# A two-layer graph kernel: prologue split anew over three engines, V's product halved, five sign buffers, 14 ring slots

### What is the reference?

```python
def _L0(h, adj, W, a):                      # graph attention
    Wh = h @ W
    a1, a2 = (a[:F_OUT, 0], a[F_OUT:, 0])
    e = (Wh @ a1)[:, None] + (Wh @ a2)[None, :]
    e = jax.nn.leaky_relu(e, negative_slope=0.2)
    scores = jnp.where(adj > 0, e, jnp.float32(NEG_INF))
    return jax.nn.elu(jax.nn.softmax(scores, axis=1) @ Wh)

def _L1(x, adj_mat, U):                     # mean over neighbours
    a = adj_mat.astype(x.dtype)
    agg = jnp.einsum('ji,jd->id', a, x)
    return jax.nn.relu(agg @ U.T / a.sum(axis=0)[:, None])

h = jnp.maximum(_layernorm(x, axis=-1), 0.0)
x = x + _L0(h, adj, W, a)
h = jnp.maximum(_layernorm(x, axis=-1), 0.0)
x = x + _L1(h, adj, U)
```

### What does the change do?

- ScalarE squares the first two quarters of x, GpSimd centres three quarters (before: two) and squares two; VectorE centres one. Of the 16 banks of Wh VectorE copies three and ScalarE 13, where it was eight each.
- The first row of s comes from four matmuls with s broadcast along the columns (before: four diagonal tiles made by GpSimd, times ones). TensorE transposes the identity 66 times near the start, with no use of the result.
- V: VectorE and GpSimd each make one of the two products of a chunk, ScalarE takes the high parts of both in one instruction, and VectorE the low parts of both in one. Before, GpSimd made the low part of its own product in two instructions.
- Five sign buffers where there were three. In odd units below 14 ScalarE makes all four signs; otherwise it makes three and VectorE one, as before.
- The ring has 14 slots instead of 15, the loads of chunks 1 to 3 come after GpSimd's squares, and strip 0's steps come later on ScalarE and VectorE; ScalarE's exponentials of alpha and beta move from unit 2 to unit 10.

The diff, cut to its core:

```diff
@@ -16,18 +16,23 @@
-SLOTS = 15
+SLOTS = 14
...
-SPARE = 7
+SPARE = 6
...
+V_UNITS = 14
+WH_ON_DVE = (0, 4, 8)
...
+WARM = 50
+WARM2 = 16
+STEPS0 = {3: 2, 5: 3, 7: 5, 8: 6, 9: 7}
...
-GB = 3
+GB = 5
...
@@ -254,50 +268,45 @@
+            def squared(g):
+                bl = slice(16 * g, 16 * g + 16)
+                pool.wait_ge(sem("i_xc_pool"), g)
+                pool.tensor_tensor(sq[:, bl, :], xs[:, bl, :], xs[:, bl, :], ALU.mult).then_inc(sem("i_sq_pool"), 1)
...
+            centred(2)
...
-            for n in range(1, B):
-                load(n)
-            pool.wait_ge(sem("i_s"), 1)
-            for b in range(B):
-                pool.tensor_scalar(diag[:, b], identf[:], s0[:, b:b + 1], 1.0, ALU.mult,
-                                   ALU.mult).then_inc(sem("i_diag"), 1)
-            def v_product(c):
+            squared(2)
+            squared(3)
+            load(1)
+            load(2)
+            load(3)
+            def v_part(c):
...
-                    pool.wait_ge(sem("v_lo2"), c - 1)
-                pool.tensor_tensor(vt[c % 2][:, 1, 0:hi - lo, :], Wh[:, lo:hi, 0:D], columns(ev2, lo, hi, D),
+                    pool.wait_ge(sem("v_lo"), c - 1)
+                pool.tensor_tensor(vt[c % 2][:, 0:hi - lo, 1], Wh[:, lo:hi, 0:D], columns(ev[:, 1, :], lo, hi, D),
...
-                if c + 1 < NV:
-                    v_product(c + 1)
-                v_low(c)
...
-                if c in (2, 3, 5, 7, 8):
-                    load({2: B, 3: B + 1, 5: B + 2, 7: B + 3, 8: B + 4}[c])
...
+                v_part(c)
+                if 2 <= c < 7:
+                    n = c + 2
...
+                    load(n)
...
@@ -457,26 +469,25 @@
-                if g % 2 == 0:
-                    need("i_mean", g + 1)
+                if g == 0:
+                    need("i_mean", 1)
...
-                if g == 0:
...
-                    dve.tensor_tensor(Wsq, Wx[0:D, 0:D], Wx[0:D, 0:D], ALU.mult).then_inc(sem("i_Wsq"), 1)
...
-            Wh_out(2)
...
-            Wh_out(4)
+            need("i_ps_UT")
+            dve.tensor_copy(UTx[0:D, 0:D], psL[0:D, 0, 0:D]).then_inc(sem("i_UT"), 1)
+            dve.tensor_copy(UTx[D:P, D:P], psL[D:P, 0, 0:D]).then_inc(sem("i_UT"), 1)
...
@@ -489,34 +500,25 @@
-            Wh_out(6)
+            Wh_out(4)
+            sum_sq(2)
...
-            sum_sq(2)
-            Wh_out(10)
...
-            need("i_ps_UT")
-            dve.tensor_copy(UTx[0:D, 0:D], psL[0:D, 0, 0:D]).then_inc(sem("i_UT"), 1)
-            dve.tensor_copy(UTx[D:P, D:P], psL[D:P, 0, 0:D]).then_inc(sem("i_UT"), 1)
-            Wh_out(12)
...
-            Wh_out(14)
...
+            need("i_Wh_act", 16 - len(WH_ON_DVE))
...
-            dve.tensor_scalar(rs2, rstd0, VMAX, None, ALU.mult).then_inc(sem("i_rs"), 1)
-            dve.tensor_scalar(rs1, rstd0, VMAX * LOW, None, ALU.mult).then_inc(sem("i_rs"), 1)
+            dve.tensor_scalar(rs, rstd0, VMAX * LOW, None, ALU.mult).then_inc(sem("i_rs"), 1)
...
-            need("i_ps_sT")
-            dve.tensor_copy(sT, psL[0:D, 0, 0:P]).then_inc(sem("i_sT"), 1)
...
@@ -540,6 +542,8 @@
+                if not dve_signs(u):
+                    return
...
@@ -591,42 +595,42 @@
+            def v_part(c):
+                lo, hi = V_CHUNKS[c]
+                if c >= 2:
+                    need("v_lo", c - 1)
+                dve.tensor_tensor(vt[c % 2][:, 0:hi - lo, 0], Wh[:, lo:hi, 0:D], columns(ev[:, 0, :], lo, hi, D),
+                                  ALU.mult).then_inc(sem("v_t"), 1)
+            def v_low(c):
+                lo, hi = V_CHUNKS[c]
+                need("v_hi", c + 1)
+                need("v_t", c + 1)
+                need("v_t2", c + 1)
+                dve.scalar_tensor_tensor(out=Vn[:, lo:hi, :, DX:DX + D], in0=Vn[:, lo:hi, :, 0:D], scalar=-LOW,
+                                         in1=vt[c % 2][:, 0:hi - lo], op0=ALU.mult,
+                                         op1=ALU.add).then_inc(sem("v_lo"), 1)
...
-            def v_part(c):
-                lo, hi = V_CHUNKS[c]
-                if c >= 2:
-                    need("v_lo1", c - 1)
-                dve.tensor_tensor(vt[c % 2][:, 0, 0:hi - lo, :], Wh[:, lo:hi, 0:D], columns(ev1, lo, hi, D),
-                                  ALU.mult).then_inc(sem("v_t1"), 1)
-            def v_low(c):
-                lo, hi = V_CHUNKS[c]
-                need("v_hi1", c + 1)
-                need("v_t1", c + 1)
-                dve.scalar_tensor_tensor(out=V[:, lo:hi, DX:DX + D], in0=V[:, lo:hi, 0:D], scalar=-LOW,
-                                         in1=vt[c % 2][:, 0, 0:hi - lo, :], op0=ALU.mult,
-                                         op1=ALU.add).then_inc(sem("v_lo1"), 1)
+            need("i_rs")
+            dve.scalar_tensor_tensor(out=ev, in0=e12, scalar=g_inv, in1=rs.unsqueeze(1).broadcast_to([P, 2, NB]),
+                                     op0=ALU.mult, op1=ALU.mult).then_inc(sem("i_ev"), 1)
+            need("i_ev")
...
+            below(0)
...
-            below(0)
-            v_part(1)
+            masks(0)
...
-            masks(0)
+            need("i_ps_sT")
+            dve.tensor_copy(sT, psA[0:D, 3, 0:P]).then_inc(sem("i_sT"), 1)
+            v_part(1)
...
@@ -636,22 +640,20 @@
...
-                if u == 0:
-                    v_part(2)
-                if u % 2 == 0 and u // 2 + 2 < NV:
-                    v_low(u // 2 + 2)
-                if u % 2 == 1 and u // 2 + 3 < NV:
-                    v_part(u // 2 + 3)
+                if u // 2 + 2 < NV:
+                    (v_low if u % 2 else v_part)(u // 2 + 2)
...
-                if u >= US:
+                if US <= u < 2 * US:
+                    post(0, STEPS0.get(u - US, -1) if u > US + 2 else -1)
+                elif u >= US:
...
-                if u == 11:
+                if u == 13:
...
-                if u == 13:
+                if u == 15:
...
@@ -688,51 +690,55 @@
             def wh_out(g):
+                if g in WH_ON_DVE:
+                    return
...
+                               psA[:, g % 2, 0:4 * (D + 2)], ACT.Copy).then_inc(sem("i_Wh_act"), 1)
...
+            need("w_landed", 48)
+            act.activation(Wsq, Wx[0:D, 0:D], ACT.Square).then_inc(sem("i_Wsq"), 1)
+            need("i_xc_dve")
+            act.activation(sq[:, 0:16, :], xs[:, 0:16, :], ACT.Square).then_inc(sem("i_sq_act"), 1)
...
+                    wh_out(2 * g - 2)
...
-                if 1 <= g < 5:
-                    q, bl = g - 1, slice(16 * (g - 1), 16 * (g - 1) + 16)
-                    need(("i_xc_dve", "i_xc_pool")[q % 2], q // 2 + 1)
-                    act.activation(sq[:, bl, :], xs[:, bl, :], ACT.Square).then_inc(sem("i_sq"), 1)
+                if g == 1:
+                    need("i_xc_pool", 1)
+                    act.activation(sq[:, 16:32, :], xs[:, 16:32, :], ACT.Square).then_inc(sem("i_sq_act"), 1)
+            wh_out(14)
...
-            def v_high(c):
-                (lo, hi), buf = V_CHUNKS[c], vt[c % 2]
-                need("v_t2", c + 1)
-                act.activation(V[:, lo:hi, VP:VP + D], buf[:, 1, 0:hi - lo, :], ACT.Copy).then_inc(sem("v_hi2"), 1)
-                need("v_t1", c + 1)
-                act.activation(V[:, lo:hi, 0:D], buf[:, 0, 0:hi - lo, :], ACT.Copy, scale=1 / LOW).then_inc(sem("v_hi1"), 1)
-            need("i_e", 2)
-            act.activation(Vk[:, :, :, D], e12, ACT.Copy, scale=VMAX).then_inc(sem("v_den_hi"), 1)
...
+            def v_high(c):
+                lo, hi = V_CHUNKS[c]
+                need("v_t", c + 1)
+                need("v_t2", c + 1)
+                act.activation(Vn[:, lo:hi, :, 0:D], vt[c % 2][:, 0:hi - lo], ACT.Copy, scale=1 / LOW).then_inc(sem("v_hi"), 1)
...
             def below(u):
...
-                    for l in range(2 - q // (PAIRS - 1) if u else 2 - 2 * q):
+                    for l in range((2 - q if u else 2 - 2 * q) if dve_signs(u) else 2):
...
@@ -765,14 +771,19 @@
...
-                if u >= US + 2:
+                if US + 2 <= u < 2 * US + 2:
+                    post(0, STEPS0.get(u - 2 - US, -1) if u > US + 4 else -1)
+                elif u >= US + 2:
...
+                below(u)
...
-                below(u)
-                if u % 2 == 1 and u // 2 + 2 < NV:
-                    v_high(u // 2 + 2)
-                if u == 2:
+                if u == 0:
+                    need("i_e", 2)
+                    act.activation(Vk[:, :, :, D], e12, ACT.Copy, scale=VMAX).then_inc(sem("v_den_hi"), 1)
+                if u >= 3 and u % 2 == 1 and u // 2 + 1 < NV:
+                    v_high(u // 2 + 1)
+                if u == 10:
...
@@ -797,8 +808,12 @@
+            for _ in range(WARM):
+                pe.transpose(pT[1][:, 0:P], ident[:], ident[:])
...
+            for _ in range(WARM2):
+                pe.transpose(pT[1][:, 0:P], ident[:], ident[:])
...
@@ -826,33 +843,40 @@
...
-                if g == 9:
+                if g == 3:
...
+            def s_first(b):
```

(123 more changed lines are left out.)

### What did one profiled run look like?

How to read it: one execution, slowest core, us unless ns; L and a number is a source line. 1 busy time by engine, 2 the same in 40 slices (tenths; PEclk the granted TensorE clock), 3 DMA queues, 4 the chain that set the end, 5 groups by cost and what they waited for, 6 DMA issues and landing times.

```text
span 889.2 us, 33437 instructions
## 1 busy us (share of the span) xinstructions
PE 860.0 (97%) x14676; PEld 852.1 (96%) x14676; DVE 697.9 (78%) x1247; ACT 560.5 (63%) x996; POOL 303.4 (34%) x595
## 2 busy tenths in 40 slices
PE   5889999999999999999999999999999999999997
PEld 4789999999999999999999999999999999999996
DVE  6879778778787878778787877778787877877676
ACT  4478886767576666767576666757666676676101
POOL 3543433233342314233241323333231423332423
PEclk9699999999999999999999999999999999999999
DMA  7999999998888896988889797988889698820133
GB/s 139 117 126 108 121 113 121 113 111 94 85 102 92 99 105 87 101 85 102 86 106 100 87 105 92 95 86 102 89 103 106 72 104 86 91 29 8 44 73 84
DMA packets 53746, 83.77 MB, mean 94 GB/s; under 512 B 10656, under 2 KB 18912, under 8 KB 53600
## 3 DMA queue, kind: packets, MB, share of 16 engines
q0 software_dynamic: 33792, 67.11, 76.8%
q1 hardware_dynamic: 18608, 13.47, 5.4%
q10 hardware_dynamic: 1200, 1.05, 0.4%
HBM read 278.73 MB, written 4.23 MB: 318 GB/s over the span
## 4 chain that ended last, share of the span: by engine, by line
PE 85%; DVE 5%; ACT 4%; issue 1%; POOL 1%; POOLq 0%; DVEq 0%; ACTq 0%
PE psA L892 47%; PE psL L914 23%; PE psT L871 11%; PE psA L914 3%; ACT below L737 2%; DVE masks L555 1%; DVE masks L559 1%; DVE below L545 1%; PE psA L955 1%; POOL p L313 1%; ACT att L748 0%; DVE sums L571 0%; PE psT L946 0%; DVE adj_ring L608 0%; ACT V L723 0%
## 5 line engine op out<-in xcount | busy, mean ns | idle before, releaser
L737 ACT ACTIVATE below<-s_rows,t_column 128x512 int8<-128x512 f32 x767 | 483.2, 719 | 62.4 <-DVE masks L555 62.1
L892 PE MATMUL psA<-V,masks 128*128 128x130 f16 x8192 | 509.0, 221 | 7.5 <-DVE masks L559 7.4
L892 PEld LDWEIGHTS psA<-V,masks 128*128 128x128 fp8e4 x8192 | 477.0, 98 | 9.0 <-issue 5.0
L914 PE MATMUL psL<-h,adj_ring 128*128 128x129 f16 x3712 | 248.3, 220 | 0.2 <-DVE sums L571 0.2
L571 DVE TENSOR_TENSOR sums<-sums,psL 128x516 f32<-128x516 f32 x216 | 149.4, 692 | 125.6 <-issue 113.3
L914 PEld LDWEIGHTS psL<-h,adj_ring 128*128 128x128 fp8e4 x3712 | 219.6, 98 | 0.6 <-issue 0.3
L555 DVE TENSOR_TENSOR masks<-psT,below 128x1024 uint16<-128x1024 uint16 x256 | 175.6, 686 | 18.9 <-ACT below L737 8.0
L559 DVE TENSOR_TENSOR masks<-psT,masks 128x1024 uint16<-128x1024 uint16 x256 | 177.1, 692 | 8.9
L871 PE MATMUL psT<-ident,adj_ring 128*128 128x128 bf16 x2048 | 157.2, 220 | 0.0
L545 DVE TENSOR_SCALAR below<-s_rows,neg_t_column 128x512 int8<-128x512 f32 x257 | 136.4, 531 | 0.3 <-ACT s_rows L728 0.3
L871 PEld LDWEIGHTS psT<-ident,adj_ring 128*128 128x128 bf16 x2048 | 126.0, 98 | 0.2
(11 more groups left out here) (132 smaller groups left out, 420.8 us busy)
## 6 DMA issues: line engine op xcount, KB each, us to landing
adj_ring<-adj POOLq DMA_DIRECT2D x64, 1024.0 KB, 13.9
s_rows<-s_dram SPq DMA_DIRECT2D x15, 256.0 KB, 6.1
xb<-x SPq DMA_DIRECT2D x16, 128.0 KB, 2.9
x_dram<-xb SPq DMA_DIRECT2D x16, 128.0 KB, 5.7
out<-adj_ring SPq DMA_DIRECT2D x8, 256.0 KB, 2.6
adj_ring<-x SPq DMA_DIRECT2D x2, 512.0 KB, 5.9
adj_ring<-x ACTq DMA_DIRECT2D x2, 512.0 KB, 6.3
adj_ring<-L_gnn_W SPq DMA_DIRECT2D x2, 16.0 KB, 4.5
```

The source lines that it names most:

```text
L737: last = act.activation(G[:, u % GB, q, :, l], srow[:, u // US % SR, :], ACT.Sign, bias=tcol[:, tile:tile + 1])
L892: last = pe.matmul(psA[:, b, VW * k:VW * k + VW], mask[:, q, b * P:b * P + P, l], V[:, tile, VP * k:VP * k + VW], start=(c == 0 and q == 0 ...
L914: last = pe.matmul(sum_bank(v, i)[:, HW * t:HW * t + HW], ring[:, start:start + P], h2[:, s % 3, b, 0:HW], start=(t == 0 and b == 0), stop ...
```

### How fast was the old version?

| | before |
|---|---|
| time, median of 3 runs | 893.04 us |
| profiled execution, its own time / span | 891.13 us / 889.2 us |
| busy: PE, DVE, ACT, POOL | 860.0, 697.9, 560.5, 303.4 us |
| PE busy from 0 to 28 us / from 130 to 860 us | 15.10 of 28 us / 727.37 of 730 us |
| granted TensorE clock from 30 to 40 us, and from 130 to 860 us | 0.50, 1.00 |
| chain that ended last, by engine | PE 85%, DVE 5%, ACT 4% |
| line of attention products (L892) in that chain | 47% of the span |

### Did it help?

New time over old: 1.005, so close to no change.

The changed kernel takes 896.5 us (median of 6 runs, 895.74 to 897.17) against 892.62 us before (890.87 to 893.34): ratio 1.005, 95% interval 1.0038 to 1.0061. It is slower by 3.9 us.

What follows compares the result with a forecast made beforehand. TensorE, almost always busy from 130 us on, was taken as the bound, so gains come at the front: 3 + 1.5 + 3.5 = 8 us, giving 885 us. Stated forecast 885.5 us, between 879 and 892, with chance 0.74 of faster.

Steps and rivals of the forecast that it cites:

- The principle: TensorE is busy all but 2.6 of 730 us from 130 us; an earlier start comes off the end almost whole.
- The prologue: Start up to t: squares and centring moved to GpSimd bring t from 28.1 to about 25 us, gain 3 us.
- The handover: From t to attention products, 10.9 us: no diagonal tiles, unit 0's masks ahead of V's low halves; gain about 1.5 us.
- Strip 0: 39 to 64 us: fewer TensorE waits for masks and alpha, against ScalarE's extra signs as pacemaker; gain about 3.5 us.
- The step that failed: Ring and later steps: fewer slots and later steps should cost nothing, since loads and sums run many units ahead.
- The strongest other side: ScalarE's extra signs starve TensorE in strip 0, clock at half: would cost 18 us, time 903 us; chance of slower 0.14.

### Why was the prediction wrong?

The kernel was forecast to be 8 us faster, and was 3.9 us slower.

**The main cause.** GpSimd issues the ring's loads, and it stood still 8 to 10 us in front of each of loads 5 to 8, until there was room for the load's descriptors (the records that say what a DMA moves). The change put one load behind each of V's chunks 2 to 6 (before: 2, 3, 5, 7 and 8), so each later product of V stood behind a held load, and V for two units came once in about 10 us, where TensorE needed about 5.7 us for two when the loads were out of the way. Attention waited 12.4 us for V (1.9 us with the loads out of the way), and lost 4.6 us more because three units after such waits ran at a granted clock of 0.52 to 0.54 (3.51, 3.44 and 3.55 us of products instead of 1.98). With nothing changed but twice the room for descriptors the kernel took 880.55 us; with loads 5 to 8 moved behind the last product of V it took 880.93 us, against 896.5 us as changed and 891 to 893 us before.

**The principle** was that TensorE is busy all but 2.6 of 730 us from 130 us on, so that what starts strip 0 sooner comes off the end almost whole. It held: with loads 5 to 8 moved behind the last product of V unit 14 started 8.9 us earlier than before, and the time fell by 10.4 us.

**The prologue** was forecast to give 3 us, because GpSimd takes two squares off ScalarE and a centring off VectorE. It gave 2.65 us: t, one of the two columns that the scores are made of, was there at 25.44 instead of 28.09 us. The squares came as the sum had them (from 16.12 us, 3.74 us long), but the rest fits by luck: the last reduction started 1.0 us after them, at 20.84 us, behind a copy of Wh, and from its end to t passed 3.4 us, not the 4.3 us taken over from the kernel before. The sum gave the 66 transposes at the start no price, and no run takes them away alone; unit 0's products still took 3.42 us at a granted clock of 0.55 (3.67 us before).

**The handover** from t to the first attention products was put at 1.5 us of gain. It gave 2.8 us: 10.9 us before, 8.15 us after (33.59 - 25.44). Of these 1.7 us come from the shorter way to the first row of s, without the diagonal tiles: ScalarE's copy of it starts 2.5 us after t instead of 4.15.

**Strip 0** was put at 3.5 us of gain, from the waits for masks and for alpha that go. From unit 0 to unit 14 the kernel before needs 46.15 us and the changed one 58.0 us, 11.9 us of loss. With loads 5 to 8 behind V it needs 42.4 us, 3.8 us of gain: the term was about right for what it counted, but it left out GpSimd. ScalarE, named as the new pacemaker, was not it: from 39 to 64 us of that run it was busy 23.71 of 25 us, and TensorE 24.75.

**The step that failed** is the sentence that fewer slots and later steps should cost nothing, since loads and sums run many units ahead. That looked at when a load lands, and there it was right: with the same 14 slots, and load 5 issued 17 us later still, nothing starved. It didn't ask what the issue of a load does to the engine that issues it. The kernel before had it in its trace: load 3 is issued at 24.34 us, after GpSimd had stood 6.84 us with no other engine named as the reason:

```profile
24.34 0.75 POOL L238 DMA_DIRECT2D adj_ring<-adj  x1 [6.84 <-issue]
...
53.62 0.81 POOL L238 DMA_DIRECT2D adj_ring<-adj  x1
```

Load 3 went out 0.3 us after load 0 had landed (11.35 us + 12.7 us). Loads 4 to 8 there were not held, since each came to its turn only after the load three ahead of it had landed: load 3 was in at 58.2 us (24.34 us + 33.9 us), and load 6 went out at 63.40. With GpSimd's work on V cut from three instructions a chunk to one, it reached its loads too early, even with their places put back where the kernel before has them: there loads 5 to 7 were still held for 9.67, 8.63 and 6.89 us. The strip's units also needed V sooner: with loads 5 to 8 out of the way unit 8 started at 59.48 us, before the change at 68.89. But what stands behind a held load decides, and there the places are most of it: with only these put back where the kernel before has them, the changed kernel took 883.11 us, 9.2 us below the kernel before beside it. In the kernel before, the new places alone cost 2.5 us (894.84 against 892.29 us).

**The strongest other side** was named as ScalarE's extra signs starving TensorE, with its clock near one half. Slower units did come, but not from the signs: with the signs shared as before the time was 897.13 us, no better. TensorE sat idle from 60 to 64.16 us for V; in the 3.4 us after that the granted clock was 0.53, about 1.2 of 2.4 GHz, and at 67.95 us it was 1.00 again (a row starts with the stretch, its length and TensorE's busy time; the granted clock is the third column from the right):

```profile
60.00:64.16 4.16, 0.00 (x0) 0.00 (x1) 1.28 (x2) 2.43 (x4) 1.62 (x2) 0.98 1.04 108
64.16:67.60 3.44, 3.44 (x34) 3.44 (x35) 2.22 (x4) 3.21 (x7) 0.00 (x0) 0.53 1.09 110
67.95:69.90 1.95, 1.95 (x36) 1.84 (x33) 1.38 (x2) 0.00 (x0) 0.37 (x1) 1.00 1.05 105
```

So the wait for V made the idle time, and the clock added to it; the change of signs made neither.

Of the 6.4 us that the changed kernel was behind at unit 14 about 1 us came back: the profiled spans differ by 5.5 us (894.7 and 889.2). From 100 to 130 us TensorE is busy 29.1 us after and 28.2 us before. The medians differ by 3.9 us; the profiled execution before took 891.13 us, where the median is 892.62.

### What carries over to other kernels?

On GpSimd the issue of a load stood in the engine's order like any other instruction, and held it up to 10.0 us until an earlier load had landed; so what is due next on that engine goes ahead of the issue, or the room for descriptors is made larger. How long the engine is held says little by itself: with 44.3 us of holds but other work behind them the kernel took 883.11 us, with 38.9 us as changed 896.5 us. When a change gives an engine less to do, ask which blocking instruction it now reaches sooner, and what stands behind that one. Idle time marked "issue" in front of a DMA instruction, even once in a prologue, is the sign to look for.

### What did the runs show of the hardware?

GpSimd stood up to 10.0 us in front of one DMA issue, 38.9 us in all from 28 to 130 us; with the room for descriptors doubled the same program had no such wait, while one load then took up to 57.5 us from issue to landing (32.4 us in the changed kernel) at the same DMA share of 1.06. With the smaller room a load went out 0.3 us after the load three ahead of it had landed, in all six holds that were worked out so (load 3 before; loads 3, 4, 6, 7 and 8 after). The Trainium skill, in "DMA: Bandwidth & Descriptors", section "SWDGE vs HWDGE vs iDMA", says that GpSimd computes the descriptors of its DMAs and appends them to rings in a part of SBUF set aside for them. The runs agree in that more room there took the holds away. What the issue does when no room is left is shown by the runs alone: it waits, and GpSimd with it.
